# A two-layer graph network: the second layer's projection in three fp16 terms, a new order of work, and rewritten weight preparation

**Profiler page.** How to read it: one execution, slowest core, us unless ns; L and a number is a source line. 1 busy time by engine, 2 the same in 40 slices (tenths; PEclk the granted TensorE clock), 3 DMA queues, 4 the chain that set the end, 5 groups by cost and what they waited for, 6 DMA issues and landing times.

```text
span 828.7 us, 27132 instructions
## 1 busy us (share of the span) xinstructions
PE 757.9 (91%) x8776; PEld 625.0 (75%) x8776; DVE 666.2 (80%) x2015; ACT 595.5 (72%) x1865; POOL 504.4 (61%) x733
## 2 busy tenths in 40 slices
PE   0128999999999999999999999999999999999983
PEld 0117788888888888888888888888888888888762
DVE  1635888888888888888888888888888898888863
ACT  0035877877787787877878777787777877787852
POOL 3245566766676666766667666676666766676441
PEclk9959999999999999999999999999999999999997
DMA  7000244324333333433343335333343333332242
GB/s 209 9 13 11 43 78 79 76 65 78 85 79 69 72 78 85 78 69 72 78 84 77 69 73 78 84 76 66 73 84 81 71 72 73 78 68 54 52 78 58
DMA packets 165976, 59.55 MB, mean 72 GB/s; under 512 B 138448, under 2 KB 165456, under 8 KB 165840
## 3 DMA queue, kind: packets, MB, share of 16 engines
q1 hardware_dynamic: 165840, 57.83, 34.4%
HBM read 15.86 MB, written 8.39 MB: 29 GB/s over the span
## 4 chain that ended last, share of the span: by engine, by line
POOL 45%; issue 41%; PE 6%; DVE 4%; DMA 1%; POOLq 1%; SPq 1%; ACT 1%; DVEq 0%; ACTq 0%
POOL e_split L343 9%; POOL e_split L341 8%; POOL eTn L333 7%; POOL rstd L355 5%; POOL mask_mha L371 5%; POOL absent L370 4%; POOL mask_gat L373 3%; POOL diag L326 3%; PE bank L769 2%; POOLq L55 1%; DMA x_in<-in_x_dram 1%; PE bank L974 1%; DVE z L597 1%; DVE top L721 1%; POOL prod L312 1%
## 5 line engine op out<-in xcount | busy, mean ns | idle before, releaser
L355 POOL TENSOR_TENSOR rstd<-var,minus_half 128x1 f32<-128x1 f32 x128 | 71.7, 560 | 239.9 <-DVE var L591 232.8
L467 ACT ACTIVATE e<-bank,nmx,q_power 128x128 f32<-128x128 f32 x512 | 185.7, 477 | 5.6 <-DVE nmx L726 5.6
L343 POOL TENSOR_TENSOR e_split<-e,e_split 128x512 f16<-128x512 f32 x128 | 153.1, 1196 | 10.3
L793 PE MATMUL bank<-w,h1T 128*128 128x258 f32 x512 | 122.3, 381 | 0.7 <-DVE shift L564 0.7
L769 PE MATMUL bank<-w_split,hT 128*128 128x260 f16 x768 | 99.5, 280 | 14.6 <-DVE hT L569 14.6
L417 ACT ACTIVATE eT<-lr,nmx 128x128 f32<-128x128 f32 x256 | 99.0, 396 | 4.4 <-DVE nmx L678 4.4
L793 PEld LDWEIGHTS bank<-w,h1T 128*128 128x128 f32 x512 | 92.2, 190 | 11.9 <-DVE shift L564 1.1
L769 PE MATMUL bank<-h2T,proj_split 128*128 128x128 f16 x1536 | 96.8, 220 | 0.2
L769 PEld LDWEIGHTS bank<-w_split,hT 128*128 128x128 f16 x768 | 71.4, 99 | 31.6 <-issue 15.0
L769 PEld LDWEIGHTS bank<-h2T,proj_split 128*128 128x128 f16 x1536 | 89.0, 98 | 1.5 <-DVE h2T L569 0.5
L486 ACT ACTIVATE attT<-bank 128x256 f16<-128x256 f32 x64 | 24.6, 385 | 88.4 <-PE bank L875 88.3
(11 more groups left out here) (118 smaller groups left out, 1991.1 us busy)
## 6 DMA issues: line engine op xcount, KB each, us to landing
x_in<-in_x_dram SPq DMA_DIRECT2D x64, 128.0 KB, 2.1
out_dram<-x_out SPq DMA_DIRECT2D x64, 128.0 KB, 1.7
adj_in<-in_adj_dram SPq DMA_DIRECT2D x64, 64.0 KB, 2.3
e3T<-e_split SPq DMA_TRANSPOSE x128, 3.1
w<-in_L_gnn_W_dram SPq DMA_DIRECT2D x2, 256.0 KB, 3.2
w<-in_L_gnn_W_dram SPq DMA_DIRECT2D x1, 512.0 KB, 6.7
att<-in_L_gnn_att_src_dram SPq DMA_DIRECT2D x1, 256.0 KB, 4.6
att<-in_L_gnn_att_dst_dram SPq DMA_DIRECT2D x1, 256.0 KB, 5.9
```

The source lines that it names most:

```text
L343: pool.tensor_tensor(e3_split[:, g.two, half, 1], e, e3_split[:, g.two, half, 0], ALU.subtract).then_inc(s[low_set], 1)
L355: pool.tensor_tensor(rstd[:, g.two, which:which + 1], var[:, g.two, which:which + 1], minus_half[:, :], ALU.pow).then_inc(s[rstd_set], 1)
L467: ins = act.activation(e3[:, g.two, h, :], S[:, h // 4, (h % 4) * N:(h % 4 + 1) * N], ACT.Exp, bias=nmx3[:, g.two, h:h + 1], scale=q_power ...
L793: ins = pe.matmul(X2[:, 0:D + 2], h1T[:, g.two, k * F:(k + 1) * F], w2[:, k, :], start=k == 0, stop=k == H - 1)
```

**Old kernel.**

| | before |
|---|---|
| median of three runs | 830.63 us |
| profiled execution: its time, its span | 830.55 us, 828.7 us |
| TensorE (PE) busy | 757.9 us (91%) |
| VectorE (DVE) busy | 666.2 us (80%) |
| ScalarE (ACT) busy | 595.5 us (72%) |
| GpSimd (POOL) busy | 504.4 us (61%) |
| PE busy from 80 to 400 us | 318.88 of 320 us |
| PE busy from 0 to 60 us | 9.03 us |
| mean granted TensorE clock | 0.978 |

**Task.**

```python
def gat_layer(x, mask, W, a_src, a_dst, bias, concat):
    xl = (x @ W).reshape(B, N, H, F)
    asrc = jnp.einsum('bnhf,hf->bnh', xl, a_src)
    adst = jnp.einsum('bnhf,hf->bnh', xl, a_dst)
    e = jax.nn.leaky_relu(asrc[:, :, None, :] + adst[:, None, :, :], 0.2)
    attn = jax.nn.softmax(jnp.where(mask[..., None], e, -1e9), axis=1)
    out = jnp.einsum('bsdh,bshf->bdhf', attn, xl)
    return (out.reshape(B, N, H * F) if concat else out.mean(axis=2)) + bias

h = relu(layernorm(x))
h = elu(gat_layer(h, mask, W1, att_src1, att_dst1, b1, concat=True))      # 4 heads of 128
x = x + gat_layer(h, mask, W2, att_src2, att_dst2, b2, concat=False)      # (128 x 512) @ (512 x 256), 1 head
h = relu(layernorm(x))
q, k, v = h @ Wq, h @ Wk, h @ Wv                                          # 8 heads of 32
attn = softmax(where(adj, q @ k.T / sqrt(32), -inf))
x = x + relu(attn @ v) @ Wo
```

**Change tried.** The second layer's activation is computed times a power of two (`h1_scale`, from a bound worked out in `prepare_b1`), its high fp16 half is made by ScalarE (`h1_high`), the low half by GpSimd (`h1_low`), and `project2` multiplies three fp16 terms. W2 is scaled and split by VectorE. The results are scaled back in the exponential and where VectorE takes them out of PSUM. The maxima over partitions go through a TensorE transpose and a matmul with ones in place of `partition_all_reduce`. Half of the products for W1 move from VectorE to GpSimd. `x[1]`, `x[2]` and `adj[0]` are loaded earlier, the preparation of W1 stands a step earlier, all five lists are in a new order with other graph numbers, and the PSUM banks and the waits that guard them are new. The diff, cut; the waits that only follow from the new banks and order are left out:

```diff
-        largest = sb("largest", [128, 6])
-        largest_all = sb("largest_all", [128, 6])
-        power = sb("power", [128, 6])
-        scale = sb("scale", [128, 6])
+        largest = sb("largest", [128, 8])
+        row_largest = sb("row_largest", [128, 2])
+        largest_diag = sb("largest_diag", [128, 8])
+        power = sb("power", [128, 8])
+        scale = sb("scale", [128, 8])
...
+        h1_split = sb("h1_split", [128, 2, 2, HF], F16)
+        w2_split = sb("w2_split", [128, 2, H, D + 2], F16)
...
-        XL = bank[:, 4:6, :]
-        T1 = bank[:, 3]
-        ABT = bank[:, 0, 0:N // 2].bitcast(F16)
-        Z = bank[:, 7]
-        ET = bank[:, 1]
-        O1 = bank[:, 0]
-        X2 = bank[:, 2]
-        Z2 = bank[:, 6]
-        ET2 = bank[:, 3]
-        O2 = bank[:, 3]
-        T2 = bank[:, 5]
-        QK = bank[:, 5]
-        V = bank[:, 4]
-        S = bank[:, 6:8, :]
+        XL = bank[:, 6:8, :]
+        T1 = bank[:, 6]
+        ABT = bank[:, 2, 0:N // 2].bitcast(F16)
+        Z = bank[:, 4]
+        ET = bank[:, 6]
+        O1 = bank[:, 1]
+        X2 = bank[:, 3]
+        Z2 = bank[:, 5]
+        ET2 = bank[:, 0]
+        O2 = bank[:, 0]
+        T2 = bank[:, 7]
+        QK = bank[:, 7]
+        V = bank[:, 0]
+        S = bank[:, 4:6, :]
         AV = bank[:, 1]
-        T3 = bank[:, 0]
-        WO = bank[:, 0]
-
-        names = """ident_set ones_set pick_set w1_in w2_in proj_in w1_prod w1_set w2_prod w2_set largest_set largest_all_set power_set scale_set q_power_set w_scaled
-            w1_high w1_low split_high split_low b1_plus_one w2_summed shift2_set
+        T3 = bank[:, 3]
+        WO = bank[:, 2]
...
             def load_x(g):
-                if g.n == 0:
+                if g.n < 3:
...
-            sp.dma_start(x_in[:, 0, :], x[0]).then_inc(x_here[0], 16)
+            for n in range(2):
+                sp.dma_start(x_in[:, n, :], x[n]).then_inc(x_here[n], 16)
...
+            sp.dma_start(x_in[:, 2, :], x[2]).then_inc(x_here[2], 16)
+            sp.dma_start(adj_in[:, 0, :], adj[0]).then_inc(adj_here[0], 16)
...
+            def picks():
+                pool.memset(pick[:, :, :, :], 0.0).then_inc(s["pick_set"], 1)
...
             def products_w1():
-                pool.wait_ge(s["largest_set"], 2)
-                pool.partition_all_reduce(largest_all[:, 0:2], largest[:, 0:2], 128, bass.bass_isa.ReduceOp.max).then_inc(s["largest_all_set"], 1)
+                pool.wait_ge(s["w1_in"], 16 * 5)
+                for k in range(KD):
+                    pool.tensor_tensor(prod[:, 2 * k + 1, :].rearrange("p (a c) -> p a c", a=2), w1[:, k, :, 0:HF // 2],
+                                       att1[:, 1, :].rearrange("p (a c) -> p a c", a=2), ALU.mult).then_inc(s["w1_prod"], 1)
...
-                pool.wait_ge(s["largest_set"], 3)
-                pool.partition_all_reduce(largest_all[:, 2:6], largest[:, 2:6], 128, bass.bass_isa.ReduceOp.max).then_inc(s["largest_all_set"], 1)
...
+            def h1_low(g):
+                done(pool, s["h1T_set"], g)
+                done(pool, s["h1_high"], g)
+                free(pool, s["x2_done"], g)
+                pool.tensor_tensor(h1_split[:, g.two, 1, :], h1T[:, g.two, :], h1_split[:, g.two, 0, :], ALU.subtract).then_inc(s["h1_low"], 1)
...
-                (e3_last_halves, 10), (rsqrt1, 3), (masks, 4), (rsqrt2, 8), (normalise, 6), (diagonal2, 7),
-                (e3_first_halves, 9),
-            ], graphs), before={5: lambda: (products_w1(), products_w2()), 6: lambda: (split_low(0), split_low(1)), 7: lambda: split_low(2), 8: lambda: split_low(3)})
+                (e3_last_halves, 9), (masks, 4), (rsqrt1, 3), (h1_low, 6), (rsqrt2, 7), (normalise, 5), (diagonal2, 6),
+                (e3_first_halves, 8),
+            ], graphs), before={4: lambda: (products_w1(), picks()), 5: products_w2, 6: lambda: (split_low(0), split_low(1)), 7: lambda: split_low(2), 8: lambda: split_low(3)})
...
-                act.activation(ex[:, g.two, :], O1[:, :], ACT.Exp, bias=minus_one[:, :]).then_inc(s["ex_set"], 1)
+                act.activation(ex[:, g.two, :], O1[:, :], ACT.Exp, bias=exp_shift[:, :], scale=h1_unscale[:, 0:1]).then_inc(s["ex_set"], 1)
+
+            def h1_high(g):
+                done(act, s["h1T_set"], g)
+                free(act, s["x2_done"], g)
+                act.activation(h1_split[:, g.two, 0, :], h1T[:, g.two, :], ACT.Copy).then_inc(s["h1_high"], 1)
...
-                (v_copy, 10), (abT_copy, 6), (gat2_leaky, 8), (gat1_copy, 7), (gat2_exp, 8), (qk_copy, 9), (gat1_leaky, 6),
-                (gat2_copy, 8), (elu_exp, 7), (gat1_exp, 6), (att_copy, 11), (mha_exp_first, 9), (mha_exp_last, 9), (relu2, 8),
-                (relu1, 4),
+                (gat2_leaky, 7), (gat1_leaky, 5), (gat2_exp, 7), (qk_copy, 8), (elu_exp, 6), (gat2_copy, 7), (relu1, 4),
+                (att_copy, 10), (h1_high, 6), (gat1_exp, 5), (mha_exp_first, 8), (mha_exp_last, 8), (relu2, 7), (abT_copy, 4),
+                (v_copy, 8), (gat1_copy, 5),
...
+            def power_of_two(n, first, last):
+
+                rows = last - first
+                dve.wait_ge(s["largest_turned"], n + 1)
+                dve.tensor_reduce(row_largest[0:rows, n:n + 1], S[0:rows, n, 0:128], AX.X, ALU.max).then_inc(s["row_largest_set"], 1)
+                dve.wait_ge(s["row_largest_set"], n + 1)
+                dve.tensor_scalar(largest_diag[0:rows, first:last], ident[0:rows, 0:rows], row_largest[0:rows, n:n + 1], None,
+                                  ALU.mult).then_inc(s["largest_diag_set"], 1)
+                dve.wait_ge(s["largest_spread"], n + 1)
+                dve.tensor_scalar(power[:, first:last], S[:, n, 128:128 + rows], 2.0 ** -60, None, ALU.max).then_inc(s["power_set"], 1)
+                dve.wait_ge(s["power_set"], 2 * n + 1)
...
+            def prepare_b1():
...
+                dve.tensor_scalar(h1_scale[:, :].bitcast(I32), bits, -1.0, float((254 + 13) << 23), ALU.mult, ALU.add).then_inc(s["h1_scale_set"], 1)
+                dve.tensor_scalar(h1_unscale[:, :].bitcast(I32), bits, 1.0, -float(13 << 23), ALU.mult, ALU.add).then_inc(s["h1_scale_set"], 1)
+                dve.tensor_scalar(exp_shift[:, :], bits, -math.log(2.0) * 2.0 ** -23, (127 + 13) * math.log(2.0) - 1.0, ALU.mult, ALU.add).then_inc(s["h1_scale_set"], 1)
...
+                dve.wait_ge(s["w2_set"], 2)
+                dve.wait_ge(s["w2_in"], 16 * 4)
+                for j, part in enumerate((slice(0, D), slice(D, D + 2))):
+                    dve.tensor_reduce(largest[:, 6 + j:7 + j], w2[:, :, part], AX.XY, ALU.max, apply_absolute_value=True).then_inc(s["largest_set"], 1)
+                power_of_two(1, 2, 8)
...
+                for part, split, factor in parts:
+                    dve.tensor_scalar(split[:, 0], part, factor, None, ALU.mult).then_inc(s["w2_high"], 1)
+                dve.wait_ge(s["w2_high"], 2)
+                for part, split, factor in parts:
+                    dve.scalar_tensor_tensor(out=split[:, 1], in0=part, scalar=factor, in1=split[:, 0],
+                                             op0=ALU.mult, op1=ALU.subtract).then_inc(s["w2_low"], 1)
...
 
                 done(dve, s["ex_set"], g)
-                free(dve, s["x2_done"], g)
-                dve.scalar_tensor_tensor(out=h1T[:, g.two, :], in0=ex[:, g.two, :], scalar=1.0, in1=O1[:, :],
+                free(dve, s["h1_high"], g)
...
-                dve.tensor_tensor(ab2[:, g.two, :], X2[:, D:D + 2], shift2[:, :], ALU.subtract).then_inc(s["ab2_set"], 1)
+                dve.scalar_tensor_tensor(out=ab2[:, g.two, :], in0=X2[:, D:D + 2], scalar=x2_power[:, 1:2], in1=shift2[:, :],
+                                         op0=ALU.mult, op1=ALU.subtract).then_inc(s["ab2_set"], 1)
...
-                dve.tensor_tensor(xl2[:, g.two, :], X2[:, 0:D], b2_all[:, :], ALU.add).then_inc(s["xl2_set"], 1)
+                dve.scalar_tensor_tensor(out=xl2[:, g.two, :], in0=X2[:, 0:D], scalar=x2_power[:, 0:1], in1=b2_all[:, :],
+                                         op0=ALU.mult, op1=ALU.add).then_inc(s["xl2_set"], 1)
...
-                (relu1_low, 5), (v_low, 10), (xl2_evac, 8), (norm1_apply, 4), (gat2_scores, 8), (norm1_moments, 2),
-                (gat2_recip, 8), (qk_low, 9), (variance1, 2), (gat1_scores, 6), (elu, 7), (residual1, 8), (mha_max, 9),
-                (norm2_moments, 8), (ab_high, 5), (variance2, 8), (gat1_recip, 6), (att_low, 11), (ab_low, 5), (xl_evac, 5),
-                (norm2_apply, 8), (ab2_evac, 7), (att_norm, 10), (residual2, 11), (relu2_low, 8),
-            ], graphs), before={5: lambda: (prepare_w1(), prepare_b1()), 6: prepare_w2})
+                (norm1_moments, 3), (att_norm, 10), (gat2_scores, 7), (v_low, 9), (variance1, 3), (gat1_scores, 5),
+                (qk_low, 8), (elu, 6), (gat2_recip, 7), (att_low, 10), (relu1_low, 4), (residual1, 7), (mha_max, 8),
```

(124 more changed lines are left out.)

39 lines of the change are left out of this document (17 added, 22 removed).

**Effect.** Faster: a run takes 3.2% less time than it did.

The changed kernel took 804.89 us (median of 4 runs, 804.35 to 805.22) against 831.21 us of the kernel before beside it: the ratio is 0.9682, 95% interval 0.9665 to 0.9699. That is a gain of 26 us where 43 us were forecast, and 2 us above the range.

A forecast was written before the change was run, and what follows sets the result against it. The prediction took TensorE to bound the steady part, and summed 830.6 - 24 (steady part) - 15 (start) - 3 (end) to about 788 us, range 776 to 803.

The forecast's parts named there:

- the steady part: Repeated steps over 64 graphs: 27 us from the projection less 3 us for waits, a gain of 24 us.
- the start: Before the steady part: earlier loads and no reduction gaps, against new W2 and h1-bound work on VectorE; net gain 15 us.
- the end: The pipeline's last TensorE piece comes one step earlier, worth some 3 us.
- TensorE bounds the steady part, and the narrower projection takes 0.42 us out of a step: Second projection: 1.75 us in fp32 becomes 1.33 us in fp16, 27 us over 64 graphs if TensorE stays the bound.
- Other engines have room, 3 us in all for waits: Steady part: ScalarE and GpSimd stay under 11.12 us a step with added work, VectorE over 90%; 3 us off for waits.
- The chains within one step could make TensorE wait: Steady part, way to slower: TensorE waits over 0.7 us a step, step 11.8 us, about 832 us; chance of slower 0.03.
- Earlier loads and preparation: 8 us: Start: VectorE waits until 17.62 us for the second graph's load; earlier loads and W1 preparation give about 8 us.
- Around the reduction over partitions, most of 13 us goes, against 6 us of new work: net 7 us: Start: GpSimd's gaps of 6.00 and 7.08 us mostly go; W2 scaling, maxima, splitting and h1 bound cost VectorE about 6 us.

**Why the prediction was right in its direction and too high in its gain.**

The main cause of the gain is the second projection in three fp16 terms. Where nothing else disturbed, a kernel with it took 793.04 us and the same kernel with the fp32 product 818.02 us: 25 us, from 1.75 to 1.33 us on TensorE in each of 64 steps. The kernel before took 830.76 us beside that fp32 kernel, so the shorter start (8.9 us in the traces), the end and the rest are worth 12.7 us. The changed kernel's own order gives 804.89 - 793.04 = 11.9 us of this back, nearly all of it in the 63 steps from the first second projection to the last (707.1 us against 696.0). So the measured 26 us are 25.0 + 12.7 - 11.9; the three are differences between the same kernels, and that they add up is no check of them.

By the traces of before and after, the steady part, the start and the end gained 14.4 + 9.4 + 2.1 = 25.9 us, where 24 + 15 + 3 = 42 us were forecast.

- **TensorE bounds the steady part, and the narrower projection takes 0.42 us out of a step (27 us).** Right. The projection went from 1.75 us to 1.33 us in the trace, and the pair of kernels above shows 25.0 us. The step as a whole got only 11.54 - 11.28 = 0.26 us shorter, for the reason in the next item.
- **Other engines have room, 3 us in all for waits.** This is the step that failed most. ScalarE, VectorE and GpSimd did have room on the mean (105.0, 110.1 and 92.7 us of 120). But the step was 11.28 us and not 11.12 or so, and the 63 steps gained 14.4 us where 24 were forecast. GpSimd's normalisation of the attention (1.04 us, two tensors from SBUF) runs beside VectorE's `z` of the second norm, an operation from SBUF to SBUF that takes 0.41 us alone. It did so in the kernel before too, but there `z` started 0.47 us into it and took 0.71 us; in the new order `z` starts 0.16 us into it and takes 1.03 us. The last residual behind it was late, and TensorE waited for that at the transpose of the coefficients: with the residual cut to 8 of its 256 columns, the extra time at this transpose went, though `z` stayed at 1.04 us (that kernel took 836.63 us all the same, as another pair of operations then collided). With the same work moved so that the normalisation and `z` don't meet, `z` took 0.41 us, the step was 11.14 us and the kernel 793.04 us instead of 804.89. So the collision costs about 12 us, and the term for waits should have been that and not 3.
- **The chains within one step could make TensorE wait** was named as the way to a slower kernel. A wait of that kind came, but of about 0.15 us in a step and not of 0.7, and its cause was not the chain's length but a collision inside it. The load on GpSimd that the change adds has at most a small part in it: without the subtraction for the low half the kernel took 803.67 us.
- **Earlier loads and preparation: 8 us.** Right. The first projection of the first graph started at 34.23 us before and at 26.32 after.
- **Around the reduction over partitions, most of 13 us goes, against 6 us of new work: net 7 us.** Mis-sized; it gave 1.5 us. The span to the first second projection became 9.4 us shorter, 7.9 us of which were there already at the first projection. The traces show where the rest went (VectorE's timeline, before and after):

```profile
33.66 0.42 DVE L569 SCALAR_TENSOR_TENSOR hT<-bank,hT 128x256 f16<-128x256 f32 x1
45.53 0.17 DVE L506 TENSOR_SCALAR power<-largest_all 128x4 f32<-128x4 f32 x1 [7.41 <-POOL largest_all L315]
48.59 0.41 DVE L569 SCALAR_TENSOR_TENSOR hT<-bank,hT 128x256 f16<-128x256 f32 x1
```

```profile
25.76 0.42 DVE L631 SCALAR_TENSOR_TENSOR hT<-bank,hT 128x256 f16<-128x256 f32 x1
31.12 2.27 DVE L594 TENSOR_REDUCE largest<-proj 128x4 f32<-128x2048 f32 x1
33.31 2.33 DVE L598 TENSOR_REDUCE w<-prod 128x4 f32<-128x1024 f32 x2
35.68 1.29 DVE L603 TENSOR_REDUCE largest<-w 128x1 f32<-128x1024 f32 x2
40.59 1.42 DVE L616 SCALAR_TENSOR_TENSOR w_split<-w,scale,w_split 128x1024 f16<-128x1024 f32 x2
43.27 0.41 DVE L631 SCALAR_TENSOR_TENSOR hT<-bank,hT 128x256 f16<-128x256 f32 x1
```

  From one graph's low half to the next it was 48.59 - 33.66 = 14.9 us before and is 43.27 - 25.76 = 17.5 us now. VectorE had waited 7.41 us there; now the maxima of the projections, which stood ahead of this stretch, and the maxima and splitting of W2 fill the hole and more. Of the second gap of 7.08 us a part was won: the next stage, from the second to the third graph's first projection, is 4.1 us shorter (14.5 to 10.4). This account is read from the two traces; no kernel with the old reduction in the new start was run.
- **The end: 3 us.** It is 2.1 us shorter.

The three terms alone don't bring their 25 us: with them in the old lists and banks the kernel took 821.8 us, as TensorE then waited 0.33 us in a step, on the mean, for GpSimd's low half. The 63 steps took 719.5 us, 2.0 us less than in the kernel before.

The Trainium skill, page "SBUF — State Buffer", section "SBUF: two separate sides", says that VectorE and GpSimd share a pair of ports to SBUF, that it is an exclusive lock, and that of a VectorE operation in a two-port mode (or with two inputs in SBUF, beside a GpSimd one that reads SBUF) and a GpSimd operation, whichever starts first has it to its end while the other waits. The traces agree on the whole: `z` ended 0.15 us behind GpSimd's operation when it started 0.07 to 0.16 us after it (1.24 and 1.03 us long), 0.14 us behind it when it started 0.47 us after it (0.71 us long), and kept its 0.40 us when it started 0.19 us before. That `z` runs in a two-port mode is inferred from this; no trace shows the mode. The same page, section "Who interferes with whom", says that a VectorE instruction with at most one input in SBUF and outside the two-port modes doesn't contend. The traces agree: the subtraction that the change adds on GpSimd runs beside VectorE's residual of the graph layers (a product and a sum of one tile in PSUM and one in SBUF) and beside its maximum over the scores (from PSUM), and with it and without it these took 474 and 1212 ns, from 400 to 520 us.

**What to carry to other kernels.**

When an order of work is changed, write down what GpSimd runs beside each VectorE operation from SBUF to SBUF, and at which moment of it that operation starts, and not only each engine's load: a meeting of 1.04 us with 0.40 us cost 12 us in 64 steps, and moving three pieces of work by one to three places in two lists gave it back. Where such a pair misses by 0.2 us, a change that only removes work can bring it together (836.63 us with a shorter residual), so an experiment that takes work away prices that work only if the neighbours' durations stay the same. A gap of an engine in the start is worth the gap less all that the engine behind it must now do there.

**What was not expected of the hardware.**

- VectorE's `z` of 128x256 fp32 from SBUF took 404 to 412 ns alone, 1037 ns beside an operation of 1039 ns on GpSimd and 1240 ns beside one of 1155 ns.
- A scale read from a tile, where it had been a constant, made operations longer: ScalarE's exponential of 128x512 took 683 ns with the bias from a tile and 778 ns with a scale from a tile as well (778 also where nothing collided). VectorE's `h1T` took 688 ns with a constant and 747 with a scalar from a tile. `xl2` took 414 ns as a sum and 468 as a product, with a scalar from a tile, and a sum; there the operation changed too.
- The transpose of the coefficients held TensorE's stream for 0.12 us and not for 0.06 where TensorE had stalled ahead of it. The extra went when the stall went, in the kernel with the short residual and in the one without the collision. That the waits of the next transpose are handled late because of the stall was argued, and not tested apart.
